# Attention probabilities turned by DMA transposes, attention output held in PSUM over 16 heads, engine loops unrolled

## The chip, the core and the metric

The kernel runs on one core of a Trainium2 chip. The metric is the device time of one execution in microseconds (us); the median of three runs of the kernel before is 296.57 (296.55 to 296.81). The engines are TensorE (PE, with its weight loads as PEld), VectorE (DVE), ScalarE (ACT), GpSimd (POOL) and SyncE (SP), which only issues DMAs.

## What is computed

One transformer layer over x of 4 batches x 256 tokens x 256 values, in float32: attention with 16 heads of width 128 and a causal mask, then a router that mixes in 8 of 64 expert biases. Each half is layer-normed on its way in and on its way out and added to x.

```python
h = layernorm(x)
q, k, v = (einsum('bsd,hed->bhse', h, W) for W in (W_Q, W_K, W_V))
scores = where(causal, -1e9, einsum('bhse,bhme->bhsm', q, k) / sqrt(128))
z = einsum('bhsm,bhme->bhse', softmax(scores), v)
x = x + layernorm(einsum('bhse,hde->bsd', z, W_O))
h = layernorm(x)
p = softmax(h @ router_weight.T + router_bias)
w, idx = top_k(p, 8)
x = x + layernorm(h * sum(w) + einsum('tk,tkh->th', w, expert_bias[idx]))
```

## The kernel before

The work is cut into 64 units, one for each head of each batch (`UNITS`), unit n being head n mod 16 of batch n div 16; a unit is also called a head below. To keep float32 accuracy with float16 matmuls every operand is held as a high and a low float16 part, and each product is the sum of three matmuls (high x high, high x low, low x high; `SPLIT`). The high part is written by ScalarE, the low part by VectorE as the difference.

Within a unit the data goes through these steps. TensorE projects queries and keys (`project_qk`, L959, into `qk_ps`); ScalarE writes `qk_hi` (L514), VectorE `qk_lo` (L764). TensorE multiplies them (`scores`, L928 and L931, into `s_ps`). VectorE adds the mask, negates and finds the maximum (`negate_scores`, L737 and L739). ScalarE takes the exponentials (L504, L506), VectorE inverts the row sums (L773), GpSimd scales `probs` (L418, L420). TensorE transposes the three 128x128 blocks of float32 `probs` into `pT_ps` (`turn_probs`, L944); ScalarE and VectorE split them into `pT_hi` (L496) and `pT_lo` (L756). TensorE multiplies them with the values (`values`, L994 and L997, into `z_ps`), ScalarE and VectorE split z (L554, L804), and TensorE applies the output weights (the lines at L1035, into `o_ps`). The values are projected for two heads at a time (`project_v`, L979), and split on ScalarE (L520) and VectorE (`v_low`, L716) every second unit.

All of this is a software pipeline written out by hand. One unit U on TensorE runs scores of U+1, the transposes of U, project_qk of U+2, the output product of U-1, half a project_v, finishing steps if there are any, and values of U. VectorE runs in its order negate_scores of U+1, z_lo of U-1, probs_low of U, v_low in even units, finishing steps, the inversion of U+1, and qk_lo of U+2; ScalarE runs z_hi, probs_high of U, the exponentials of U+1, qk_hi of U+2, and v_hi in odd units. Each engine executes its own queue in order, and semaphores tie the queues together.

During the first 12 units the weights are still loaded (16 DMAs of 512 KB on the SP queue) and split: GpSimd scales two parts (L405, L407) and subtracts one (L429), ScalarE and VectorE (`weights_low`, L588) do the rest.

The output product is accumulated in `o_ps` over 8 heads; VectorE then adds it to `attn` in SBUF (`add_attention`, L612). Each of the 8 token tiles has finishing steps (`finish`: normalising, router, top-k, mixing, output), which run over 8 units in the order of the tables `STEPS`, on all engines. Six tiles are finished within the stream of units, the last two after it on lanes 1 and 2, partly together with the end of the sixth. Units 16 to 55 run in engine loops (`Fori`) of 8 units; the rest is written out.

## Time and profile before

| | |
|---|---|
| median of three runs | 296.57 us (296.55 to 296.81) |
| profiled execution, span from first to last instruction | 294.6 us |
| TensorE busy | 278.8 us (95%), 2644 matmuls |
| VectorE busy | 224.2 us (76%) |
| ScalarE busy | 186.5 us (63%) |
| GpSimd busy | 131.3 us (45%) |
| DMA queue of SP | 10.65 MB, 9.9% of 16 DMA engines' span |

The profile is of one execution. Its span is taken from the first to the last instruction; the device time holds some 2 us more. An instruction's time runs from its start to its end, so that back-to-back operations overlap: what an engine's queue advances by is the distance between starts. A row of a timeline gives start and length in us, the engine, the line, and the operation with the tile that it writes and those that it reads; in square brackets stands the idle time of the engine just before, and what released it.

### The profile page before, as it was taken

The page shows a single profiled execution, that of the slowest core. Times are in us where ns is not written, and L with a number is a line of the kernel's source. Part 1 is how long each engine was busy: PE and PEld are TensorE (multiplying, and loading weights), DVE is VectorE, ACT ScalarE, POOL GpSimd, SP SyncE. Part 2 cuts the span into 40 slices and gives each one's busy share as a digit, 9 for nine tenths or more (in the row PEclk, how much of TensorE's full clock was granted, in tenths as well). Part 3 has the DMA queues.
Part 4 walks back from the last instruction along what each step waited for, and adds up shares of the span by engine and source line. Part 5 has one row for each costly group of instructions (what it writes and reads, how often), then busy time and mean ns, then how long its engine had stood idle before and what let it go on. Part 6 is the DMA issues. An engine that isn't in the chain of part 4 may idle for free.

```text
span 294.6 us, 8326 instructions
## 1 busy us (share of the span) xinstructions
PE 278.8 (95%) x2644; PEld 246.2 (84%) x2644; DVE 224.2 (76%) x744; ACT 186.5 (63%) x541; POOL 131.3 (45%) x272
## 2 busy tenths in 40 slices
PE   6989999999999999999999999999999999999771
PEld 5767889899998988899898988899898998898560
DVE  4887999996787677776787577776787577776795
ACT  4876778776666566666666566666666576666320
POOL 5699999872224224332244224332244224432055
PEclk9999999999999999999999999999999999999995
DMA  7993300000000000000000000000000000000001
GB/s 261 399 393 123 135 0 2 2 0 3 2 0 3 2 1 2 18 0 0 0 18 0 0 0 0 18 0 0 0 18 0 0 0 0 21 0 2 0 1 53
DMA packets 4947, 10.90 MB, mean 37 GB/s; under 512 B 640, under 2 KB 2880, under 8 KB 4928
## 3 DMA queue, kind: packets, MB, share of 16 engines
q1 hardware_dynamic: 4928, 10.65, 9.9%
q8 instruction: 11, 0.18, 0.3%
q14 instruction: 8, 0.07, 0.1%
HBM read 9.60 MB, written 1.05 MB: 36 GB/s over the span
## 4 chain that ended last, share of the span: by engine, by line
PE 78%; POOL 10%; DVE 6%; issue 4%; ACT 1%; DMA 1%; POOLq 0%; DVEq 0%
PE qk_ps L959 25%; PE o_ps L1035 13%; PE v_ps L979 12%; PE pT_ps L944 7%; PE z_ps L994 6%; PE s_ps L931 6%; PE s_ps L928 3%; PE z_ps L997 3%; POOL probs L420 2%; POOL w_lo L429 2%; POOL probs L418 1%; POOL w_raw L405 1%; PE aux_ps L908 1%; DVE xn L306 1%; POOL w_hi L407 1%
## 5 line engine op out<-in xcount | busy, mean ns | idle before, releaser
L418 POOL TENSOR_SCALAR probs<-probs,inv_sum 128x128 f32<-128x128 f32 x63 | 24.5, 389 | 122.6 <-DVE inv_sum L773 122.6
L959 PE MATMUL qk_ps<-xT_hi,w_hi 128*128 (+1 forms) x252 | 61.9, 273 | 0.4 <-DVE xT_lo L602 0.4
L959 PE MATMUL qk_ps<-xT_lo,w_hi 128*128 (+1 forms) x252 | 61.9, 273 | 0.0
L764 DVE SCALAR_TENSOR_TENSOR qk_lo<-qk_ps,qk_hi 128x512 f16<-128x512 f32 x63 | 43.5, 690 | 12.1 <-ACT qk_hi L514 9.8
L959 PE MATMUL qk_ps<-xT_hi,w_lo 128*128 (+1 forms) x252 | 48.1, 273 | 0.0
L496 ACT ACTIVATE pT_hi<-pT_ps 128x384 f16<-128x384 f32 x64 | 31.4, 491 | 26.1 <-PE pT_ps L944 25.5
L554 ACT ACTIVATE z_hi<-z_ps 128x256 f16<-128x256 f32 x64 | 24.5, 383 | 36.6 <-PE z_ps L997 35.7
L737 DVE CUSTOM_DVE_ANT_0 neg_scores<-s_ps,mask 128x128 f32<-128x128 f32 x64 | 18.6, 290 | 36.4 <-PE s_ps L931 36.3
L514 ACT ACTIVATE qk_hi<-qk_ps 128x512 f16<-128x512 f32 x63 | 36.4, 578 | 3.5 <-PE qk_ps L959 3.5
L1035 PE MATMUL o_ps<-w_hi,z_hi 128*128 (+1 forms) x127 | 34.7, 273 | 2.3 <-DVE z_lo L804 1.7
L756 DVE SCALAR_TENSOR_TENSOR pT_lo<-pT_ps,pT_hi 128x384 f16<-128x384 f32 x64 | 35.1, 549 | 0.9 <-ACT pT_hi L496 0.7
L1035 PE MATMUL o_ps<-w_hi,z_lo 128*128 (+1 forms) x127 | 34.6, 273 | 0.0
L1035 PE MATMUL o_ps<-w_lo,z_hi 128*128 (+1 forms) x127 | 34.6, 273 | 0.0
L944 PE MATMUL pT_ps<-ident,probs 128*128 128x128 f32 x192 | 31.7, 274 | 1.7 <-POOL probs L420 1.7
L979 PE MATMUL v_ps<-w_hi,xT_hi 128*128 (+1 forms) x128 | 31.4, 273 | 0.5 <-DVE w_lo L588 0.5
L420 POOL TENSOR_SCALAR probs<-probs,inv_sum 128x256 f32<-128x256 f32 x63 | 31.6, 502 | 0.0
L506 ACT ACTIVATE probs<-neg_scores,neg_max 128x256 f32<-128x256 f32 x64 | 31.5, 492 | 0.0
L979 PE MATMUL v_ps<-w_lo,xT_hi 128*128 (+1 forms) x128 | 31.4, 273 | 0.0
L520 ACT ACTIVATE v_hi<-v_ps 128x512 f16<-128x512 f32 x32 | 19.1, 596 | 19.3 <-PE v_ps L979 19.3
L959 PEld LDWEIGHTS qk_ps<-xT_hi,w_hi 128*128 (+1 forms) x252 | 24.6, 98 | 4.4 <-issue 2.2
L504 ACT ACTIVATE probs<-neg_scores,neg_max 128x128 f32<-128x128 f32 x64 | 25.7, 401 | 3.6 <-DVE neg_max L739 3.3
L804 DVE SCALAR_TENSOR_TENSOR z_lo<-z_ps,z_hi 128x256 f16<-128x256 f32 x64 | 26.9, 420 | 0.5 <-ACT z_hi L554 0.5
(164 smaller groups left out, 760.5 us busy)
## 6 DMA issues: line engine op xcount, KB each, us to landing
w_raw<-in_weights_dram SPq DMA_DIRECT2D x16, 512.0 KB, 6.2
out_dram<-out_sb SPq DMA_DIRECT2D x8, 128.0 KB, 1.7
x_sb<-in_x_dram SPq DMA_DIRECT2D x3, 256.0 KB, 8.3
x_sb<-in_x_dram SPq DMA_DIRECT2D x2, 128.0 KB, 2.1
rw_sb<-in_router_w_dram SPq DMA_DIRECT2D x1, 64.0 KB, 9.0
eb_sb<-in_expert_b_dram SPq DMA_DIRECT2D x1, 64.0 KB, 8.9
rb_sb<-in_router_b_dram SPq DMA_DIRECT2D x1, 32.0 KB, 8.7
```

Source lines behind the costliest of these rows:

```text
L418: nc.gpsimd.tensor_scalar(probs[:, s, 0:P], probs[:, s, 0:P], inv_sum[:, s, 0:1], P_SCALE, ALU.mult, ALU.mult)
L420: nc.gpsimd.tensor_scalar(probs[:, s, P:3 * P], probs[:, s, P:3 * P], inv_sum[:, s, 1:2], P_SCALE, ALU.mult, ALU.mult).then_inc(probs_scal ...
L496: nc.scalar.activation(pT_hi[:, k % 2, :], pT_ps[:, 0:3 * P], ACT.Copy).then_inc(pT_hi_done, 1)
L506: nc.scalar.activation(probs[:, s, P:3 * P], neg_scores[:, s, P:3 * P], ACT.Exp, bias=neg_max[:, s, 1:2], scale=-1.0, accum_out=row_sum[:, ...
L514: nc.scalar.activation(qk_hi[:, k % 2, :], qk_bank(t, k)[:, :], ACT.Copy, scale=QKV_DOWN).then_inc(qk_hi_done, 1)
L756: nc.vector.scalar_tensor_tensor(out=pT_lo[:, k % 2, :], in0=pT_ps[:, 0:3 * P], scalar=1.0, in1=pT_hi[:, k % 2, :], op0=ALU.mult, op1=ALU. ...
L764: nc.vector.scalar_tensor_tensor(out=qk_lo[:, k % 2, :], in0=qk_bank(t, k)[:, :], scalar=QKV_DOWN, in1=qk_hi[:, k % 2, :], op0=ALU.mult, o ...
L804: nc.vector.scalar_tensor_tensor(out=z_lo[:, (k + 1) % 2, :], in0=z_ps[:, 0:SEQ], scalar=Z_DOWN, in1=z_hi[:, (k + 1) % 2, :], op0=ALU.mult ...
L944: last = nc.tensor.transpose(pT_ps[:, n * P:(n + 1) * P], probs[:, k % 2, n * P:(n + 1) * P], ident[:, :])
L959: last = nc.tensor.matmul(qk_bank(t, k)[:, part * SEQ:(part + 1) * SEQ], w[i][:, h, base + c * P:base + (c + 1) * P], xT[j][:, c, cols], s ...
L979: last = nc.tensor.matmul(v_ps[(k // 2 + 1) % 2][:, a * 2 * DH:(a + 1) * 2 * DH], xT[i][:, c, bass.ds(b * SEQ + a * P, P)], w[j][:, bass.d ...
L1035: last = nc.tensor.matmul(dst, z[i][:, s, a * P:(a + 1) * P], w[j][:, h, OW:OW + D], start=(n == 0 and (ends or (k == 1 and a == 0))), sto ...
```

## The change

The transposes of `probs` leave TensorE for units 0 to 62. ScalarE and VectorE now split the scaled `probs` before the turn, into `p_split` (float16, high and low), and the SP queue issues one DMA transpose for the high part and one for the low part of each unit, 128x384 float16 each, into one of four slots (`TURNS`) of `pT`. `values` of unit U-1 now stands where that of U stood, one unit later, and waits for the two DMAs; z and the output product follow one unit later too. The last unit still turns on TensorE, into `qk_ps`.

The PSUM bank `pT_ps` is used as a second bank for the attention output: `o_ps` has two banks, and a batch's output is accumulated over all its 16 heads in one of them. `attn`, its clearing on GpSimd and `add_attention` are gone; the statistics and the normalisation read PSUM. The tables of finishing steps start at units 18, 25, 34, 41, 50 and 57, seven units a tile, and all of the sixth tile's steps lie within the units.

All engine loops are written out, so counts are constants and the waits that went with registers are gone. On the SP queue, weight loads 10 to 15 and the stores of tiles 0 to 4 stand between the transposes of the units.

```diff
-        pT_hi = sb("pT_hi", [P, 2, 3 * P], F16)
-        pT_lo = sb("pT_lo", [P, 2, 3 * P], F16)
+        p_split = sb("p_split", [P, TURNS, 2, 3 * P], F16)
+        pT = sb("pT", [P, TURNS, 2 * 3, P], F16)
-        attn = sb("attn", [P, TILES, D], F32)
-        pT_ps = pb("pT_ps")
-        o_ps = pb("o_ps")
+        o_ps = [pb("o_ps0"), pb("o_ps1")]
...
+        FINISH_FROM = {b * HEADS + HEADS + 2 + a * 7: 2 * b + a for b in range(B - 1) for a in range(2)}
...
+            load_weights(STAGE)
+            load_weights(STAGE + 1)
+            for U in range(UNITS - 1):
+                if exists(U - TURNS):
+                    sp.wait_ge(z_summed, U - TURNS + 1)
+                sp.wait_ge(probs_high_done, U + 1)
+                sp.dma_start_transpose(pT[:, U % TURNS, 0:3, :],
+                                       p_split[:, U % TURNS, 0, :]).then_inc(pT_landed[U % TURNS][0], 16)
+                sp.wait_ge(probs_split, U + 1)
+                sp.dma_start_transpose(pT[:, U % TURNS, 3:6, :],
+                                       p_split[:, U % TURNS, 1, :]).then_inc(pT_landed[U % TURNS][1], 16)
+                if STAGE + 2 + U < HEADS:
+                    load_weights(STAGE + 2 + U)
+                e, step = finishing(U - 1)
+                if step == 0 and e > 0:
+                    store(e - 1)
+            for e in range(TILES - 3, TILES):
+                store(e)
...
-            def probs_high(t, k):
-                    act.wait_ge(probs_turned, U + 1)
-                    nc.scalar.activation(pT_hi[:, k % 2, :], pT_ps[:, 0:3 * P], ACT.Copy).then_inc(pT_hi_done, 1)
+            def probs_high(n):
+                    if exists(n - TURNS):
+                        act.wait_ge(pT_landed[n % TURNS][0], 16 * (n // TURNS))
+                    act.wait_ge(probs_scaled, n + 1)
+                    nc.scalar.activation(p_split[:, n % TURNS, 0, :], probs[:, n % 2, :],
+                                         ACT.Copy).then_inc(probs_high_done, 1)
...
-            def add_attention(t):
-                nc.vector.tensor_tensor(tiles, o_ps[:, :].rearrange("p (a d) -> p a d", a=2), tiles,
-                                        ALU.add).then_inc(attn_added, 1)
...
+            def probs_low(n):
+                    if exists(n - TURNS):
+                        dve.wait_ge(pT_landed[n % TURNS][1], 16 * (n // TURNS))
+                    dve.wait_ge(probs_high_done, n + 1)
+                    nc.vector.tensor_tensor(p_split[:, n % TURNS, 1, :], probs[:, n % 2, :],
+                                            p_split[:, n % TURNS, 0, :], ALU.subtract).then_inc(probs_split, 1)
...
+            for U in range(1, UNITS):
+                e, at = finishing(U)
+                negate_scores(U + 1)
+                z_low(U - 2)
+                if U == UNITS - 1:
+                    z_low(U - 1)
+                    last_probs_low()
+                probs_low(U)
+                if U % 2 == 0:
+                    values_low(U // 2)
+                for step in STEPS.get(at, ()):
+                    finish(0, e, step)
+                invert_sums(U + 1)
+                queries_keys_low(U + 2)
...
+            def values(n):
+                    slot = n % TURNS
+                    if n < UNITS - 1:
+                        pe.wait_ge(pT_landed[slot][0], 16 * (n // TURNS + 1))
+                        pe.wait_ge(pT_landed[slot][1], 16 * (n // TURNS + 1))
+                    else:
+                        pe.wait_ge(probs_split, UNITS)
...
+            for U in range(1, UNITS):
+                e, at = finishing(U)
+                scores(U + 1)
+                if STEPS.get(at) == "mix":
+                    finish(0, e, "mix")
+                project_qk(U + 2)
+                attend(U - 2)
+                project_v(U // 2 + 1, U % 2)
...
+                if STEPS.get(at) in ("turn mid", "route", "turn chosen"):
+                    finish(0, e, STEPS[at])
+                values(U - 1)
+            turn_last_probs()
+            attend(UNITS - 2)
+            values(UNITS - 1)
+            attend(UNITS - 1)
```

## Rows read from the trace of the kernel before

**Rows 1.** Two stretches: length, busy us by engine (instructions), granted clock, DMA share, GB/s

```profile
20.00:50.00 30.00, 28.51 (x275) 25.04 (x274) 27.17 (x79) 21.86 (x61) 27.82 (x43) 1.00 0.26 92
100.00:150.00 50.00, 49.90 (x484) 44.42 (x483) 36.13 (x129) 32.23 (x97) 16.72 (x41) 1.00 0.01 3
```

**Rows 2.** Timeline of TensorE: transposes of units 61 and 62, what follows

```profile
267.98 0.49 PE L944 MATMUL pT_ps<-ident,probs 128*128 128x128 f32 x3
268.31 0.27 PE L959 MATMUL qk_ps<-xT_hi,w_hi 128*128 128x256 f16 x1
271.92 0.49 PE L944 MATMUL pT_ps<-ident,probs 128*128 128x128 f32 x3
```

**Rows 3.** Timeline of VectorE in one unit

```profile
131.03 0.29 DVE L737 CUSTOM_DVE_ANT_0 neg_scores<-s_ps,mask 128x128 f32<-128x128 f32 x1 [1.29 <-PE s_ps L931]
131.93 0.55 DVE L756 SCALAR_TENSOR_TENSOR pT_lo<-pT_ps,pT_hi 128x384 f16<-128x384 f32 x1
132.39 0.68 DVE L716 SCALAR_TENSOR_TENSOR v_lo<-v_ps,v_hi 128x512 f16<-128x512 f32 x1
132.99 0.15 DVE L773 RECIPROCAL inv_sum<-row_sum 128x2 f32<-128x2 f32 x1
133.21 0.69 DVE L764 SCALAR_TENSOR_TENSOR qk_lo<-qk_ps,qk_hi 128x512 f16<-128x512 f32 x1
```

**Rows 4.** Timeline of ScalarE in the same unit

```profile
131.71 0.40 ACT L504 ACTIVATE probs<-neg_scores,neg_max 128x128 f32<-128x128 f32 x1
132.60 0.57 ACT L514 ACTIVATE qk_hi<-qk_ps 128x512 f16<-128x512 f32 x1
```

**Rows 5.** Timeline of VectorE at the start

```profile
11.78 0.69 DVE L764 SCALAR_TENSOR_TENSOR qk_lo<-z_ps,qk_hi 128x512 f16<-128x512 f32 x1
13.34 0.29 DVE L737 CUSTOM_DVE_ANT_0 neg_scores<-s_ps,mask 128x128 f32<-128x128 f32 x1 [0.20 <-PE s_ps L931]
```

**Rows 6.** Timelines of GpSimd and VectorE in the weight units

```profile
26.83 1.16 POOL L429 TENSOR_TENSOR w_lo<-w_raw,w_hi 128x512 f16<-128x512 f32 x1
30.35 1.60 POOL L429 TENSOR_TENSOR w_lo<-w_raw,w_hi 128x512 f16<-128x512 f32 x1
...
30.05 0.87 DVE L588 SCALAR_TENSOR_TENSOR w_lo<-w_raw,w_hi 128x512 f16<-128x512 f32 x1
```

**Rows 7.** Timelines of VectorE: neg_scores of units 2, 12 and 63

```profile
18.12 0.28 DVE L737 CUSTOM_DVE_ANT_0 neg_scores<-s_ps,mask 128x128 f32<-128x128 f32 x1
...
61.02 0.28 DVE L737 CUSTOM_DVE_ANT_0 neg_scores<-s_ps,mask 128x128 f32<-128x128 f32 x1
...
272.23 0.29 DVE L737 CUSTOM_DVE_ANT_0 neg_scores<-s_ps,mask 128x128 f32<-128x128 f32 x1 [0.54 <-PE s_ps L931]
```

**Rows 8.** Timelines of VectorE around the "norm attn" of a tile

```profile
118.67 0.29 DVE L737 CUSTOM_DVE_ANT_0 neg_scores<-s_ps,mask 128x128 f32<-128x128 f32 x1 [0.45 <-PE s_ps L931]
...
122.72 0.41 DVE L306 TENSOR_SCALAR attn_n<-attn,mv_attn,rstd_attn 128x256 f32 x1 [1.19 <-POOL rstd_attn L300]
123.05 0.29 DVE L737 CUSTOM_DVE_ANT_0 neg_scores<-s_ps,mask 128x128 f32<-128x128 f32 x1
```

**Rows 9.** Timeline of all engines in a unit with "mix"

```profile
143.46 0.70 PE L908 MATMUL aux_ps<-eb_sb,chosenT 64*128 64x256 f32 x2
144.08 0.28 PE L959 MATMUL qk_ps<-xT_hi,w_hi 128*128 x1
```

**Rows 10.** DMA issues (KB each, median us to landing), and SP's timeline

```profile
out_dram<-out_sb SPq DMA_DIRECT2D x8, 128.0 KB, 1.7
x_sb<-in_x_dram SPq DMA_DIRECT2D x2, 128.0 KB, 2.1
...
0.73 0.40 SPq L311 DMA_DIRECT2D x_sb<-in_x_dram  x1
```

**Rows 11.** Timelines of VectorE and GpSimd in the tail

```profile
279.31 0.43 DVE L280 BATCH_NORM_STATS2 bn_attn<-attn 128x6 f32<-128x256 f32 x1
...
288.97 0.73 POOL L392 TENSOR_TENSOR out_sb<-y_n,x_mid 128x256 f32<-128x256 f32 x1
```

## What I expect of the change, before seeing it run

> **What bounds the kernel now.** First I asked each stage how busy its engines are [rows 1]. From 100 to 150 us TensorE is busy 49.90 of 50 us; VectorE has 36.13, ScalarE 32.23 and GpSimd 16.72. From 20 to 50 us, while the weights are still split, TensorE has 28.51 of 30, but GpSimd 27.82 and VectorE 27.17: three engines are nearly full there. A cut in TensorE's work therefore counts in the long stage and hardly in the first one.
>
> Then TensorE's order in a head [rows 2]. The three transposes start at 267.98, the next matmul at 268.31, so they take 0.33 us of its stream (the 0.49 is latency); a plain head, transpose to transpose, takes 271.92 - 267.98 = 3.94. Without them TensorE needs 3.94 - 0.33 = 3.61.
>
> Then what stands beside TensorE. scores of a head cannot start before that head's qk_lo, which closes a loop over two other engines. From the start of neg_scores to the first exponential: 131.71 - 131.03 = 0.68. From there ScalarE runs both exponentials and then qk_hi: 132.60 - 131.71 = 0.89. qk_lo starts 133.21 - 132.60 = 0.61 later and lasts 0.69 [rows 3, 4]. The last link, end of qk_lo to scores to the next neg_scores, shows where TensorE stood waiting, early on: qk_lo ends at 12.47, neg_scores starts at 13.34, so 0.87 [rows 5]. Sum: 0.68 + 0.89 + 0.61 + 0.69 + 0.87 = **3.74 us**. Today the loop is hidden under 3.94. Its ScalarE order (probs_high, exponentials, queries_keys_high) and its VectorE order are the same after the change.
>
> **The change part by part.** *Steady heads.* The transposes' 0.33 goes, but the loop ends last at 3.74: I count 3.94 - 3.74 = 0.20 a head. VectorE does not lengthen it: probs_low is 132.39 - 131.93 = 0.46 of its queue today; subtracting from SBUF instead of PSUM, with as many columns, I leave it at 0.46 (w_lo, two SBUF inputs and 512 columns, takes up to 0.87 [rows 6]; three quarters of that is 0.65, so between 0.46 and 0.65). In heads with v_lo (0.60) the queue still reaches the inversion at 132.99 and waits for qk_hi until 133.21, so 0.2 is spare. Before, the neg_scores of heads 12 and 63 start at 61.02 and 272.23 [rows 7]: 211.2 us = 51 x 3.94 + 10.3, the 10.3 being the finishing steps of six tiles. After: 51 x 3.74 = 190.7.
>
> *Finishing steps.* These are no longer hidden by TensorE either. "norm attn" waits on VectorE for GpSimd's pow; neg_scores, qk_lo and all that follows is queued behind it. attn_n starts at 122.72 after 1.19 idle, and the head lasts 123.05 - 118.67 = 4.38 today [rows 8]; I keep 4.38, 0.64 over 3.74. "mix" on TensorE takes 144.08 - 143.46 = 0.62 [rows 9] and now also waits some 0.3 for chosenT behind z_hi: 0.76 over the loop's slack of 0.13. I allow 0.4 for the router matmuls and the turn of x_mid, and 0.24 for "choose". A tile costs 2.05. The new schedule starts every second tile in an even head, where v_lo (0.60) stands ahead of its steps on VectorE: 1.0 more for three tiles. Six tiles less what falls behind head 63, plus 0.5 for the last token tiles: 14.7. So this stage takes 190.7 + 14.7 = 205.4 against 211.2: **-5.8**. Bounds: -9 (even heads cost nothing, mix as today) to -2 (the 0.65 above in heads with v_lo).
>
> *Weight heads, neg_scores 2 to 12: 18.12 to 61.02 [rows 7], 4.29 each.* TensorE's 0.33 buys little beside a GpSimd that is 27.82 / 30 = 93% busy, 3.98 a head, and probs_low becomes an operation with two SBUF inputs, as w_lo is. Under w_lo GpSimd's subtraction takes 1.60 instead of 1.16 [rows 6]. For 384 of 512 columns that is 0.75 x 0.44 = 0.33 a head. 3.98 + 0.33 is 4.31 if GpSimd's present gaps of 0.31 close, 4.62 if they stay; many stand between its own dependent steps, and I take 4.42: **+1.3** over ten heads. Bounds: -3.1 (nothing collides and the gaps close) to +3.3. The Trainium skill (SBUF — State Buffer, section Who interferes with whom) says that VectorE and GpSimd contend for one pair of ports, the second one to issue blocked wholly until the first is done. By it the whole 0.46 of probs_low could fall on GpSimd, an estimate of +2.6 in place of +1.3; the 0.44 above agrees with it.
>
> *The transposes on DMA.* Nothing in this trace transposes by DMA. The nearest rows: 128 KB to DRAM lands 1.7 us after issue, 128 KB in 2.1, and the SP queue spends 0.40 on an issue [rows 10]; a transpose here moves 96 KB. Lower end: 1.7, overlapping. Upper end by these rows: 2.1 each, one after the other, 4.2 a head. I take 2.1, overlapping. SP is in order, so "low" is queued behind "high", and weight loads 10 to 15 and the stores behind both; the next user of each is heads away. Two waits decide. Latency: probs_low ends 1.36 after neg_scores and values reads its result one head later, about 4.6 us on, so landing in 2.1 is covered; without that cover every microsecond over 4.6 goes into each head. Pace: two must pass SP and the rings in 3.74.
>
> *Costed at nothing:* the clearing of attn (GpSimd waits for weights just then), the eight additions of o_ps (VectorE has a quarter of the stage free; if it were not, 0.6 each, as v_lo [rows 3], which has as many columns), and the engine loops, whose branches can cost only what the mix head holds.
>
> *Tail.* Now neg_scores 63 is at 272.23 and the span ends at 294.62: 22.4 us, and the attention statistics start at 279.31, 7.1 after [rows 7, 11]. After the change the last head still turns on TensorE, but behind values(62), which needs head 62's DMA (probs_low + 0.4 + 2.1 = 3.9 after neg_scores 63) and the chosenT copy and mix of tile 5 (until 4.2, counting VectorE's and ScalarE's steps of head 63 in their order). From there: attend 0.66, values 0.49, turns 0.33, the two copies of the turned block 1.25, values 0.5, z_hi and z_lo 0.95, attend 0.86 give 9.3 to 9.4: +2.3. Tile 5's mix rstd and output stand ahead of the attention rstd on GpSimd: +0.75. In return GpSimd's out_sb (288.97, 0.73 [rows 11]) no longer stands before the last mix rstd: -0.85. Sum **+2.2**, bounds 0 to +4.
>
> **How the numbers follow.** The profiled span is 294.6, the median of the runs 296.57; the difference, 1.95, I take as lying around the span. 294.6 - 5.8 + 1.3 + 2.2 = 292.3 of span, so **294.3 us**, a gain of 0.8%. About 0.2% is what a measurement of this kernel can tell from no change: faster means under 296.0, slower over 297.2. The case's own range, by its bounds, is 290.0 to 298.0.
>
> **The rivals.**
> *The DMA pair sets the head (slower).* If two transposes take longer than 3.74, or one lands later than 4.6, TensorE waits in values at every head. With 2.1 each in series: (4.2 - 3.74) x 51 = 23.5, so 318; it decides from 3.74 a pair on, and has no upper end in these rows. For it: two small dependent transfers a head, one queue. Against it: 0.40 an issue leaves the queue free for most of a head, and the slots give a transpose a head of cover. Chance 0.22. The Trainium skill (VectorE: DVE Perf Modes, section The three transpose paths) gives 1309 ns for a 128x128 block by DMA, 390 by TensorE. By that figure, if the six blocks of a head did not overlap, a pair would take 7.85 us, and the time, by an estimate from it, 294 + 63 x 4.1 = 553; if most of it is a fixed latency, nothing changes.
> *The full TensorE gain shows.* If the loop of 3.74 shortens (the links overlap where this trace shows them end to end), TensorE bounds at 3.61: 51 x 0.13 = 6.6 more, 287.7. For it: ScalarE's first exponential follows pT_hi directly today, so 0.68 may not be its least. Against it: neg_max itself is ready no sooner. Chance 0.10.
> *VectorE and GpSimd collide for more than is gained.* Weight heads at +3.3 and the long stage at -2: 294.6 + 3.3 - 2 + 2.2 + 1.95 = 300.1. It turns slower once heads 2 to 12 lose more than the long stage gains less the tail. For it: GpSimd has 0.31 of room a head there. Against it: only ten heads. Chance 0.12.
>
> The forecast has 0.56: of it 0.44 faster, 0.07 within 0.2%, 0.05 slower. With the rivals: faster 0.44 + 0.10 = 0.54; within 0.01 more = 0.08; slower 0.05 + 0.22 + 0.11 = 0.38. The range runs from 289.5 to 318: it leaves out most of the full-gain rival (0.08) and the half of the DMA rival beyond its price (0.11).
>
> **What would show it.** Neg_scores to neg_scores 3.7 in plain heads of 65 to 75 us, TensorE idle about 0.1 a head before scores, the releaser being VectorE's qk_lo: the loop. Idle before the first z_ps matmul with a DMA as releaser: the DMA rival. 3.6 a head and no idle: the full gain. Heads 2 to 12 at 4.4, GpSimd's operations stretched under probs_low: the collision. The statistics starting 9.3 after the last neg_scores: the tail. I am wrong if transposing DMAs land later than 4.6 or cost SP more than 1.87 each, which no row here excludes.

## The result and the profile after

The changed kernel takes 293.17 us (median of four runs, 292.82 to 293.8) beside 296.69 for the kernel before on the same chip: a ratio of 0.9886, interval 0.987 to 0.9903. The profiled span is 291.0 us; 292.3 was forecast. Each experiment below was measured beside the kernel before, which took 296.45 to 296.76 in those sets.

The profile page, busy time by engine and the chain of work that ended last (its share by engine), both of the changed kernel; in the chain of the kernel before PE had 78%, POOL 10% and DVE 6%:

```profile
PE 263.6 (91%) x2455; PEld 225.6 (78%) x2455; DVE 222.0 (76%) x734; ACT 185.4 (64%) x541; POOL 131.2 (45%) x271
...
PE 53%; DVE 18%; POOL 15%; issue 5%; ACT 4%; DMA 4%; POOLq 0%; SPq 0%; DVEq 0%; ACTq 0%
```

TensorE has 15.2 us less to do, and the span fell by 3.6. The chain says who took over: VectorE and GpSimd together 33% of it, DMA 4%. The windows, with the columns of [rows 1]:

```profile
20.00:50.00 30.00, 26.65 (x242) 22.21 (x242) 26.74 (x75) 21.45 (x60) 28.31 (x42) 0.94 0.66 155
100.00:150.00 50.00, 48.70 (x471) 42.40 (x469) 37.24 (x132) 33.23 (x100) 18.56 (x43) 1.00 0.26 54
```

In the long stage TensorE now idles 1.3 of 50 us where it had 0.1; in the weight heads GpSimd is busier than before. The three neg_scores that part the stages, on VectorE's timeline, answer to [rows 7]; the last row, the first attention statistics of the tail, answers to [rows 11]:

```profile
18.77 0.28 DVE L680 CUSTOM_DVE_ANT_0 neg_scores<-s_ps,mask 128x128 f32<-128x128 f32 x1
62.37 0.27 DVE L680 CUSTOM_DVE_ANT_0 neg_scores<-s_ps,mask 128x128 f32<-128x128 f32 x1
266.45 0.29 DVE L680 CUSTOM_DVE_ANT_0 neg_scores<-s_ps,mask 128x128 f32<-128x128 f32 x1 [0.31 <-PE s_ps L864]
276.16 0.43 DVE L251 BATCH_NORM_STATS2 bn_attn<-o_ps 128x6 f32<-128x256 f32 x1 [0.92 <-PE o_ps L939]
```

| part of the span, us | before | forecast | after |
|---|---|---|---|
| to neg_scores 2 | 18.1 | 18.1 | 18.8 |
| weight heads 2 to 12 | 42.9 | 44.2 | 43.6 |
| heads 12 to 63: 51 plain heads | 200.9 (3.94 each) | 190.7 (3.74) | 185.1 (3.63) |
| the same stage: finishing steps and the rest | 10.3 | 14.7 | 19.0 |
| from neg_scores 63 to the end | 22.4 | 24.6 | 24.6 |

So the total hides two misses that nearly cancel: plain heads gained 5.6 us more than forecast, and the rest of that stage took 4.3 back. The first row's 0.7 lies within the spread of single executions: norm_late below, with the same start, has 18.2. The experiments are about these two, and then about the DMA and GpSimd. "A head" is the distance between two neg_scores, and head n runs from neg_scores n to the next; VectorE's unit n - 1 begins with it.

### The profile page after: what moved, and what is told of

It is laid out like the page before. It is cut to its first block, busy times and chain, and to the rows that moved or that the text cites. A ratio compares the mean times of both kernels' runs of the same rounds, so it can differ in the third digit from the quotient of the medians.

```text
span 291.0 us, 7004 instructions
## 1 busy us (share of the span) xinstructions
PE 263.6 (91%) x2455; PEld 225.6 (78%) x2455; DVE 222.0 (76%) x734; ACT 185.4 (64%) x541; POOL 131.2 (45%) x271
## 3 DMA queue, kind: packets, MB, share of 16 engines
HBM read 9.60 MB, written 1.05 MB: 37 GB/s over the span
## 4 chain that ended last, share of the span: by engine, by line
PE 53%; DVE 18%; POOL 15%; issue 5%; ACT 4%; DMA 4%; POOLq 0%; SPq 0%; DVEq 0%; ACTq 0%
PE qk_ps L879 17%; PE o_ps L939 10%; PE v_ps L896 9%; PE s_ps L864 5%; PE z_ps L915 4%; PE s_ps L861 3%; DVE qk_lo L723 3%; PE z_ps L918 2%; POOL probs L397 2%; POOL w_lo L404 2%; DMA pT<-p_split 2%; DVE z_lo L689 2%; DVE w_lo L564 2%; DVE neg_scores L680 2%; POOL probs L395 2%
## 5 line engine op out<-in xcount | busy, mean ns | idle before, releaser
L879 PE MATMUL qk_ps<-xT_hi,w_hi 128*128 128x256 f16 x252 | 62.6, 275 | 0.9 <-DVE xT_lo L578 0.9
L879 PE MATMUL qk_ps<-xT_lo,w_hi 128*128 128x256 f16 x252 | 62.6, 275 | 0.0
L879 PE MATMUL qk_ps<-xT_hi,w_lo 128*128 128x256 f16 x252 | 48.6, 275 | 0.0
L464 ACT ACTIVATE z_hi<-z_ps 128x256 f16<-128x256 f32 x64 | 24.5, 383 | 33.5 <-PE z_ps L918 32.1
L939 PE MATMUL o_ps<-w_hi,z_hi 128*128 128x256 f16 x128 | 35.3, 275 | 8.9 <-DVE z_lo L689 8.7
L709 DVE TENSOR_TENSOR p_split<-probs,p_split 128x384 f16<-128x384 f32 x63 | 36.7, 582 | 1.8 <-ACT p_split L473 1.8
L473 ACT ACTIVATE p_split<-probs 128x384 f16<-128x384 f32 x63 | 32.7, 519 | 6.1 <-POOL probs L397 5.4
L939 PE MATMUL o_ps<-w_lo,z_hi 128*128 128x256 f16 x128 | 35.1, 274 | 0.0
L939 PE MATMUL o_ps<-w_hi,z_lo 128*128 128x256 f16 x128 | 35.0, 273 | 0.0
L896 PE MATMUL v_ps<-w_hi,xT_hi 128*128 128x256 f16 x128 | 31.4, 273 | 0.7 <-DVE w_lo L564 0.7
L896 PE MATMUL v_ps<-w_lo,xT_hi 128*128 128x256 f16 x128 | 31.4, 273 | 0.0
```

The source lines that it names most:

```text
L473: nc.scalar.activation(p_split[:, n % TURNS, 0, :], probs[:, n % 2, :], ACT.Copy).then_inc(probs_high_done, 1)
L709: nc.vector.tensor_tensor(p_split[:, n % TURNS, 1, :], probs[:, n % 2, :], p_split[:, n % TURNS, 0, :], ALU.subtract).then_inc(probs_split, 1)
L879: last = nc.tensor.matmul(qk_bank(n)[:, part * SEQ:(part + 1) * SEQ], w[i][:, h, base + c * P:base + (c + 1) * P], xT[j][:, c, cols], star ...
L896: last = nc.tensor.matmul(v_ps[G % 2][:, a * 2 * DH:(a + 1) * 2 * DH], xT[i][:, c, b * SEQ + a * P:b * SEQ + (a + 1) * P], w[j][:, h:h + 2 ...
L939: last = nc.tensor.matmul(o_ps[b % 2][:, a * D:(a + 1) * D], z[i][:, n % 2, a * P:(a + 1) * P], w[j][:, h, OW:OW + D], start=(m == 0 and h ...
```

## Experiments: why a plain head is 3.63 and not 3.74

The forecast had a loop of 3.74 us over VectorE, ScalarE and scores. In the changed kernel its links are the forecast's except for the last. VectorE, then TensorE, in a plain head of the changed kernel:

```profile
148.65 0.69 DVE L723 SCALAR_TENSOR_TENSOR qk_lo<-qk_ps,qk_hi 128x512 f16<-128x512 f32 x1
150.10 0.29 DVE L680 CUSTOM_DVE_ANT_0 neg_scores<-s_ps,mask 128x128 f32<-128x128 f32 x1 [0.76 <-PE s_ps L864]
```

```profile
149.40 0.23 PE L861 MATMUL s_ps<-qk_hi 128*128 128x128 f16 x1
...
149.79 0.27 PE L864 MATMUL s_ps<-qk_hi,qk_lo 128*128 128x256 f16 x1
```

qk_lo ends at 149.34, scores follows at 149.40, neg_scores at 150.10: 0.76 in all, where [rows 5] gave 0.87. The suspect is a part that the forecast costed at nothing: neg_scores had two waits, one for the mask (satisfied since the first microseconds) and one for scores; with the loops the first went.

**two_waits** puts it back:

```diff
-                    if n == 0:
-                        dve.wait_ge(consts_ready, 3)
+                    dve.wait_ge(consts_ready, 3)
                     dve.wait_ge(scores_ready, n + 1)
```

> The changed kernel with one thing put back: every neg_scores again waits for the mask's semaphore (consts_ready, long satisfied) ahead of scores_ready, as the kernel before did. Theory A: the second wait is what made the last link of the loop 0.87 in the kernel before (scores start to neg_scores 0.80 to 0.81) and 0.76 now (0.70). Then scores to neg_scores goes back to 0.80, the loop to 3.74, and a plain head from 3.63 to 3.74: 51 x 0.11 = 5.6 us, so about 298.8 us and neg_scores 12 to 63 in 209.7 instead of 204.1. Theory B: a wait that is long satisfied costs nothing, and the link shortened because TensorE's queue has no transposes behind scores: plain heads stay at 3.63, 293.2 within 0.6 us.

Measured: 296.98 us, ratio to before 1.0015 (0.9994 to 1.0036). Plain heads are 3.73 to 3.75, heads 12 to 63 take 207.8. VectorE and TensorE in one of its plain heads:

```profile
150.37 0.69 DVE L722 SCALAR_TENSOR_TENSOR qk_lo<-qk_ps,qk_hi 128x512 f16<-128x512 f32 x1
151.93 0.29 DVE L679 CUSTOM_DVE_ANT_0 neg_scores<-s_ps,mask 128x128 f32<-128x128 f32 x1 [0.87 <-PE s_ps L863]
```

```profile
151.12 0.23 PE L860 MATMUL s_ps<-qk_hi 128*128 128x128 f16 x1
...
151.51 0.27 PE L863 MATMUL s_ps<-qk_hi,qk_lo 128*128 128x256 f16 x1
```

The last link is 0.87 again, and the loop is the forecast's 3.74. The last scores matmul ends at 151.78; neg_scores starts 0.15 after it, 0.04 in the changed kernel (149.79 + 0.27 = 150.06, then 150.10). Theory A holds. The stage grew by 3.7 and not 5.6, because heads with finishing steps hide all or part of the 0.11 (4.97 stays, 4.00 becomes 4.05). With this wait in place the whole change gains nothing that can be measured.

**before_no_loops** is the other half: the kernel before with its loops written out, its waits left as they were.

```diff
-            with eng.Fori(2, LAST) as t:
+            for t in range(2, LAST):
...
```

> The kernel before with its engine loops (heads 16 to 55) written out, so that no register counts and no branches are left in them; its TensorE transposes, its waits and its schedule of the finishing steps stay. Theory A: the loops' branches and register steps are hidden beside other work but for the head of the mix: 0 to 2 us less, 295 to 296.7 us, plain heads still 3.94. Theory B: the loops were a cost in every head: the whole gain of 3.5 us shows here, about 293. Theory C: written-out code takes longer to fetch: slower than 296.7.

Measured: 296.6 us, ratio 1.0 (0.9991 to 1.001). Plain heads are 3.94; the mix head of every tile is still 4.67. Neither theory B nor C: the loops cost nothing here. The heads with the additions to attn take 3.94 too, so these were hidden, as forecast.

**before_one_wait** takes, in addition, the mask's wait out of neg_scores in the kernel before.

```diff
-                    dve.wait_ge(consts_ready, 3)
+                    if U == -1:
+                        dve.wait_ge(consts_ready, 3)
...
```

> The kernel before with its loops written out (which alone gave 296.6) and every neg_scores but the first waiting for scores_ready alone: the wait that two_waits put into the changed kernel is taken out of the kernel before. Theory A: the wait's 0.11 a head counts only where the loop over VectorE and ScalarE bounds the head; here TensorE sets 3.94 with its transposes, so plain heads stay at 3.94 and the time at 296.5 within 0.6 us, the loop's slack alone grows from 0.20 to 0.31. Theory B: the wait costs VectorE's queue in every head, whichever kernel: heads fall to 3.83, 291 us, and the DMA transposes have then brought little.

Measured: 296.68 us, ratio 0.9994 (0.9974 to 1.0014). Theory A: plain heads stay at 3.94. One sort of head moves: the one after "norm attn", where VectorE comes late and TensorE waits for its qk_lo, goes from 3.73 or 3.74 in before_no_loops to 3.62 or 3.63. That is the loop itself, seen bare in the kernel before: 3.74 with the wait, 3.63 without.

The four kernels make a square. TensorE transposes with two waits 296.6, with one 296.7; DMA transposes with two waits 297.0, with one 293.2. Neither edit gains in the time alone; together they gain 3.5. For the wait alone the reason is that TensorE's 3.94 hides the loop. For the change alone it is another: its plain heads do fall, from 3.94 to 3.74 in two_waits, 10.2 us over 51 heads, but the rest of that stage (17.1 for 10.0 in before_no_loops), the weight heads (44.0 for 42.8) and the tail (24.6 for 22.5) take that back. The wait's 0.11 then decides the sign. The change's corners hold all of the change; the second bank for the attention output and the new schedule were not run without the DMA transposes.

## Experiments: why the finishing steps cost 19 us and not 14.7

A tile whose steps begin in an odd unit now runs through heads of 4.89, 3.62, 3.83, 4.00, 3.63, 3.86 and 4.42 us. Over 3.63 that is 2.85, where 2.05 was forecast. Mix (0.79, forecast 0.76) and choose (0.23, forecast 0.24) are as forecast; route and turn cost 0.57 for 0.4, the first head 1.26 for 0.64. A tile whose steps begin in an even unit costs 3.2, forecast 3.05. Not all of the 19 us are steps. Head 12 alone holds 1.3: it takes 4.91 and has no finishing step, but the last weight's w_lo on VectorE, issued just behind GpSimd's part of the same weight, as these rows of the changed kernel show:

```profile
65.10 1.16 POOL L404 TENSOR_TENSOR w_lo<-w_raw,w_hi 128x512 f16<-128x512 f32 x1
```

```profile
65.14 1.67 DVE L564 SCALAR_TENSOR_TENSOR w_lo<-w_raw,w_hi 128x512 f16<-128x512 f32 x1
```

In the kernel before that head takes 4.11. And a part is only the base: with the loop at the forecast's 3.74, two_waits has 207.8 - 190.7 = 17.1 in this row. So of the 4.3 over the forecast 1.9 is that heads with steps do not pass on the shorter loop, and 2.4 is the forecast's own terms, half of it head 12.

**turns_back** gives TensorE its 0.33 us a head back as work that nobody waits for.

```diff
+                    for m in range(3):
+                        nc.tensor.transpose(v_ps[G % 2][:, a * 2 * DH:a * 2 * DH + P], ident[:, :], ident[:, :])
                     for m, (i, j, c) in enumerate(SPLIT_CHUNKS):
```

> The changed kernel with TensorE's 0.33 us a head put back as work without use: three transposes of a constant, 128x128 each, ahead of the v_ps matmuls of every head; nothing waits for them. Theory A: the finishing steps cost 3.0 us a tile now and 1.7 before because TensorE's 0.33 a head hid a part of them; with the 0.33 back, plain heads are 3.94 to 3.96, a tile costs about 1.7 again, and neg_scores 12 to 63 takes 51 x 3.95 + 6 x 1.7 = 211.7 instead of 204.1: about 301 us, and some 0 to 2 more in the weight heads. Theory B: the tiles cost more because of where the new schedule puts their steps (two in three heads beside v_lo, one tile's output next to the next one's rstd), whatever TensorE does: 51 x 3.95 + 6 x 3.0 = 219.5, about 309 us.

Measured: 305.02 us, ratio 1.0315 (1.0267 to 1.0362), between the two theories. Plain heads are 3.94, heads 12 to 63 take 216.3, so the finishing steps and the rest are 216.3 - 51 x 3.94 = 15.4. By the same sum before_no_loops has 210.9 - 200.9 = 10.0. Of the 9.0 us by which they rose, 3.6 come from the cover that TensorE's transposes gave (19.0 to 15.4). 5.4 stay whatever TensorE does: 0.8 of it is head 12 (4.92 for 4.13), and 2.9 the tiles' first heads, still 4.97 and 4.72 here and 4.37 in before_no_loops; the rest is spread over the tiles' other heads.

What stretches an odd tile's first head, GpSimd and then VectorE, at the tile whose steps begin in unit 25 of the changed kernel:

```profile
120.18 0.73 POOL L375 TENSOR_TENSOR out_sb<-y_n,x_mid 128x256 f32<-128x256 f32 x1
120.89 0.37 POOL L395 TENSOR_SCALAR probs<-probs,inv_sum 128x128 f32<-128x128 f32 x1
121.23 0.48 POOL L397 TENSOR_SCALAR probs<-probs,inv_sum 128x256 f32<-128x256 f32 x1
121.79 0.19 POOL L265 TENSOR_SCALAR var_attn<-mv_attn 128x1 f32<-128x1 f32 x1
122.07 0.55 POOL L267 TENSOR_TENSOR rstd_attn<-var_attn,minus_half 128x1 f32<-128x1 f32 x1
```

```profile
120.14 0.13 DVE L731 RECIPROCAL inv_sum<-row_sum 128x2 f32<-128x2 f32 x1
120.40 0.69 DVE L723 SCALAR_TENSOR_TENSOR qk_lo<-qk_ps,qk_hi 128x512 f16<-128x512 f32 x1
122.65 0.54 DVE L273 TENSOR_SCALAR attn_n<-o_ps,mv_attn,rstd_attn 128x256 f32<-128x256 f32 x1 [1.56 <-POOL rstd_attn L267]
123.11 0.28 DVE L680 CUSTOM_DVE_ANT_0 neg_scores<-s_ps,mask 128x128 f32<-128x128 f32 x1
```

The row sums are inverted at 120.27, but GpSimd is at out_sb of the tile before until 120.9; its scaling, then the rstd, follow late, and VectorE stands 1.56 us before attn_n with neg_scores behind it. Seven heads a tile, one tile after the other, put these two next to each other; eight a tile did not.

**odd_eight** changes one table:

```diff
-        FINISH_FROM = {b * HEADS + HEADS + 2 + a * 7: 2 * b + a for b in range(B - 1) for a in range(2)}
+        FINISH_FROM = {19: 0, 27: 1, 35: 2, 43: 3, 50: 4, 57: 5}
```

> The changed kernel with the tiles' finishing steps begun in heads 19, 27, 35, 43, 50 and 57 instead of 18, 25, 34, 41, 50 and 57: four of the six now begin in an odd head, and those at 27 and 43 have one head between them and the tile before. Theory A: a tile's first head costs 4.9 to 5.0 because v_lo stands ahead of its steps in even heads and because in odd heads the tile before runs its mix rstd and output on GpSimd just ahead of the rstd; with neither, these four heads take about 4.4, as in the kernel before (4.38): 4 x 0.5 = 2 us less, 291.2 us. Theory B: neither matters, the first head costs VectorE's wait for GpSimd's two small operations wherever it lies: 4.9 in all six, 293.2 within 0.5 us.

Measured: 290.85 us, ratio 0.9804 (0.9743 to 0.9865); heads 12 to 63 take 201.4, 2.7 less. The four tiles' first heads are 4.38, as forecast, though in part by chance: VectorE's stand is 1.05 where it was 1.19 before, and attn_n, which now reads PSUM, takes 0.54 for 0.41. The two tiles that kept their places have 4.98 and 4.91. So the start in an even unit, beside v_lo, costs the first head 0.60 and the whole tile 0.88 (28.63 for 27.75 over its seven heads; 1.0 was forecast), the neighbouring tile costs an odd one 0.51 (nothing was forecast). VectorE's stand before attn_n, in the tile that begins in unit 27:

```profile
128.86 0.54 DVE L273 TENSOR_SCALAR attn_n<-o_ps,mv_attn,rstd_attn 128x256 f32<-128x256 f32 x1 [1.05 <-POOL rstd_attn L267]
```

**norm_late** takes the wait itself away from the head's end:

```diff
-            STEPS = {0: ("attn stats", "attn moments"), 2: ("norm mid",), 4: ("logits", "negate max"),
+            STEPS = {0: ("attn stats", "attn moments"), 1: ("norm attn",), 2: ("norm mid",), 4: ("logits", "negate max"),
...
-            STEPS_AT_END = {0: ("norm attn",), 1: ("mid stats", "mid moments"), 4: ("top", "strike"),
+            STEPS_AT_END = {1: ("mid stats", "mid moments"), 4: ("top", "strike"),
```

> The changed kernel with one VectorE step moved: norm attn (attn_n, which waits for GpSimd's rstd_attn) goes from the end of a tile's first head to the middle of its second, after probs_low. Theory A: VectorE's wait for rstd_attn (1.2 to 1.6 us, with the next neg_scores, z_lo and probs_low queued behind it) is what makes the first head of a tile 4.9 to 5.0 instead of 3.63. Then that head falls to about 3.9 (attn statistics stay in it) and its second rises to about 3.8: 6 x 0.9 = 5 us less, about 288 us. Theory B: the wait only moves on: mid stats at the end of the second head waits for the residual of GpSimd, and that head rises from 3.62 to 4.5 or more: 293 within 1 us.

Measured: 287.51 us, ratio 0.9707 (0.9674 to 0.974). First heads fall from 4.97 to 4.00 and from 4.89 to 3.63, second heads are 3.63 and 3.92. VectorE no longer waits for the rstd:

```profile
93.62 0.29 DVE L680 CUSTOM_DVE_ANT_0 neg_scores<-s_ps,mask 128x128 f32<-128x128 f32 x1 [0.76 <-PE s_ps L864]
...
94.98 0.54 DVE L273 TENSOR_SCALAR attn_n<-o_ps,mv_attn,rstd_attn 128x256 f32<-128x256 f32 x1
```

GpSimd's rstd_attn had ended at 94.10; attn_n runs at 94.98 without a stand. Theory A: 5.7 us for one step moved, more than the whole change had brought. The same move in the kernel before was not run.

**norm_mix** adds the move of TensorE's mix:

```diff
-                if STEPS.get(at) == "mix":
-                    finish(0, e, "mix")
                 project_qk(U + 2)
+                if STEPS.get(at) == "mix":
+                    finish(0, e, "mix")
```

> The changed kernel with norm attn in the second head of a tile (as in norm_late, 287.5 us) and, in addition, the mix matmul on TensorE after that head's qk_ps matmuls instead of ahead of them. Theory A: TensorE waits in the mix head for ScalarE's copy of the chosen experts with its whole queue behind it, 0.8 to 0.9 a tile over a plain head (4.42 to 4.56): 6 x 0.6 = 3.6 us less, about 284 us. Theory B: VectorE's mix then waits as long for the later matmul, and qk_lo behind it: 287.5 within 0.6 us.

Measured: 286.11 us, ratio 0.9634 (0.9616 to 0.9652). The mix head goes from 4.42 (odd tiles) and 4.56 (even) to 4.34: 0.15 a tile, not 0.6, and heads 12 to 63 gain 0.8 us in the profiled executions. Theory A was too large: of the 0.71 that the head still has over 3.63, the matmul itself holds TensorE for 0.63 (0.62 before, [rows 9]). TensorE, in norm_mix:

```profile
114.07 0.70 PE L848 MATMUL aux_ps<-eb_sb,chosenT 64*128 64x256 f32 x2
114.70 0.28 PE L939 MATMUL o_ps<-w_hi,z_hi 128*128 128x256 f16 x1
```

## Experiments: the DMA transposes and their cover

SP's queue in a plain stretch of the changed kernel (second column: how long SP is at the issue), and the DMA view's line with the median time from issue to landing, which answers to [rows 10]:

```profile
146.84 1.18 SPq L310 DMA_TRANSPOSE pT<-p_split  x1
148.06 1.26 SPq L313 DMA_TRANSPOSE pT<-p_split  x1
```

```profile
pT<-p_split SPq DMA_TRANSPOSE x126, 2.4
```

A landing of 2.4 (2.1 taken), and 1.18 to 1.26 an issue, three times the 0.40 that the forecast leaned on. Both are inside its limits (4.6 to land, 1.87 an issue); a few single ones are not (four of the 126 take 4.6 to 6.1 to land, five issues 2.0 to 2.7). The next two kernels go past them in every head: one takes the cover away, the other doubles the transposes.

**same_head** removes the cover: the values of a head in the head that turns it.

```diff
-                z_high(U - 2)
+                z_high(U - 1)
...
-                z_low(U - 2)
+                z_low(U - 1)
...
-                attend(U - 2)
+                attend(U - 1)
...
-                values(U - 1)
+                if U < UNITS - 1:
+                    values(U)
...
```

> The changed kernel with the head of cover taken from the DMA transposes: values(U) runs in head U, the head in which the block is turned, instead of the next one, and z_high, z_low and attend follow one head later instead of two. Theory A: latency decides, as the forecast said: from neg_scores of a head to the end of probs_low is 1.45, the issue 0.14, the landing 2.4, values 0.5, scores to neg_scores 0.70: 5.2 to 5.3 in place of 3.63. 51 x 1.65 = 84 us, less the 19 of the finishing steps that then hide, plus some 10 in the weight heads: about 365 us, TensorE idle before z_ps with the DMA as releaser in every head. Theory B: the landing is not what the head waits for (the transposes are quicker than their record says, or TensorE's other work moves into the gap): under 310 us.

Measured, in a single run: 382.7 us. Plain heads are 5.23 to 5.27, as theory A said; the sum came out some 18 us low, mainly since the finishing steps hid only 12 of their 19 us, and the tail (29.4 for 24.6) and the way to neg_scores 2 (22.9 for 18.8) grew too. SP and TensorE in one head:

```profile
207.65 1.26 SPq L313 DMA_TRANSPOSE pT<-p_split  x1
```

```profile
210.18 0.38 PE L913 MATMUL z_ps<-pT,v_hi 128*128 128x256 f16 x2 [1.54 <-DMA pT<-p_split]
```

From the second issue to the matmul it is 2.53 us, and for 1.54 of them TensorE has nothing else to do. Over the kernel TensorE stands 90.0 us before this matmul; the trace names the DMA as releaser in 10 heads (18.8 us) and none in 51 (71.2 us), where theory A expected the DMA in every head. One head of distance in the schedule is worth some 90 us.

**double_dma** issues every transpose twice, the second time into a tensor that nothing reads; values waits for all four landings.

```diff
+                sp.dma_start_transpose(pT_again[:, U % TURNS, 0:3, :],
+                                       p_split[:, U % TURNS, 0, :]).then_inc(pT_landed[U % TURNS][0], 16)
...
```

> The changed kernel with every transpose issued twice in a row, the second one into a tensor that nothing reads; slots are reused only when both have landed. Theory A: SP's queue holds 1.18 and 1.25 us for a pair now, so four take 4.86 a head, over the 3.63 of the head: heads go to 4.9, the finishing steps hide under that: 51 x 4.9 = 250 instead of 204 in that stage, about 340 us. The point from which the DMA sets the head is then one pair of 3.63, and the change runs at two thirds of it (2.43). Theory B: the queue's time is no pace (the next transpose is taken in while the one before runs elsewhere): heads stay at 3.63, under 298 us.

Measured, in a single run: 390.2 us. SP's queue over one head and into the next:

```profile
199.64 1.20 SPq L311 DMA_TRANSPOSE pT<-p_split  x1
200.88 1.26 SPq L313 DMA_TRANSPOSE pT_again<-p_split  x1
202.19 1.26 SPq L316 DMA_TRANSPOSE pT<-p_split  x1
203.49 1.26 SPq L318 DMA_TRANSPOSE pT_again<-p_split  x1
204.84 1.20 SPq L311 DMA_TRANSPOSE pT<-p_split  x1
...
207.39 2.01 SPq L316 DMA_TRANSPOSE pT<-p_split  x1
```

SP is hardly ever free, and the head is what the queue takes: 5.1 to 5.3 in 24 of the 51 heads from 12 on, 5.5 on average, since some issues take 2.0 and more, as the last row does. Theory A in its mechanism: a transpose holds the queue 1.24 to 1.35 us from start to start. Its sum of 340 was 50 us low: the stage took 281.7 and not 250, the weight heads, which it left out, 57.7 for 43.6, and the tail 29.8 for 24.6. So SP's transposes can set the head, as the forecast's first rival had it; the change's pair takes 2.5 of 3.63 a head.

In the changed kernel TensorE waited for the transposes once: for head 0's pair, which landed 6.1 and 5.1 us after issue, while weight loads 8 and 9, 1 MB issued before them, were still moving. values of head 0 stands in TensorE's queue ahead of the scores of head 3. TensorE in that head, VectorE's qk_lo for the same scores, and the windows before and after (columns of [rows 1]):

```profile
22.39 0.38 PE L915 MATMUL z_ps<-pT,v_hi 128*128 128x256 f16 x2 [2.36 <-DMA pT<-p_split]
...
22.89 0.22 PE L861 MATMUL s_ps<-qk_hi 128*128 128x128 f16 x1
```

```profile
20.93 0.69 DVE L723 SCALAR_TENSOR_TENSOR qk_lo<-qk_ps,qk_hi 128x512 f16<-128x512 f32 x1
```

```profile
18.00:22.00 4.00, 2.03 (x18) 1.57 (x17) 4.00 (x9) 2.47 (x7) 4.00 (x6) 1.00 1.27 233
22.00:25.00 3.00, 2.61 (x19) 2.06 (x20) 2.21 (x9) 1.34 (x5) 2.83 (x5) 0.70 1.04 295
25.00:28.00 3.00, 3.00 (x23) 2.39 (x21) 1.95 (x5) 1.55 (x4) 2.91 (x6) 0.73 0.65 149
23.50:26.50 3.00, 3.00 (x16) 2.12 (x14) 2.13 (x8) 1.53 (x6) 2.74 (x6) 0.50 0.85 229
28.00:31.00 3.00, 3.00 (x33) 2.70 (x31) 2.82 (x9) 2.25 (x7) 2.10 (x4) 1.00 0.55 182
```

After the idle 2.36 us TensorE's granted clock is 0.70 and 0.73 in two windows of three microseconds: from 23.5 to 26.5 it is 0.50, the lower of its two levels (1.2 GHz for 2.4), while it works all the time. Both have a price. qk_lo had ended at 21.62, and the scores start at 22.89: 1.27 us later, where a plain head has 0.06. And the twelve qk_ps matmuls of head 3 take 2.6 us at the lower clock for 1.3 in a plain head. Heads 2 and 3 together take 10.1 us here and 9.0 in the kernel before; heads 4 to 11 did not grow (33.5 for 33.9). Not all of it reaches the end of the stage: in turns_back the stall is 1.61 us, the clock stays at 1.00 and heads 2 and 3 take 8.3, but heads 4 to 11 then 34.8, together 43.1 for 43.6.

## Experiments: the weight heads

**psum_low** lets VectorE's probs_low read a PSUM bank in heads 0 to 12, so that one of its inputs no longer comes from SBUF.

```diff
+                    src = o_ps[1][:, 0:3 * P] if n < 13 else probs[:, n % 2, :]
-                    nc.vector.tensor_tensor(p_split[:, n % TURNS, 1, :], probs[:, n % 2, :],
+                    nc.vector.tensor_tensor(p_split[:, n % TURNS, 1, :], src,
...
+            nc.vector.memset(o_ps[1][:, :], 0.0)
```

> The changed kernel with probs_low of heads 0 to 12 reading its first input from PSUM (a cleared bank, so that the low half of the probabilities is wrong in these heads) instead of SBUF; p_split high stays the other input. Theory A: two SBUF inputs on VectorE collide with GpSimd, which is near full in the weight heads: neg_scores 2 to 12 goes from 43.6 back to 42.3 (the 1.3 of the forecast), about 292 us, with GpSimd's 128x512 operations (823 and 770 ns on average over the kernel, up to 1.14 us) shorter under it. Theory B: GpSimd is the bound there with or without it (its own scaling of the weights and the tokens' rstd): 43.6 and 293.2 within 0.5 us.

Measured: 294.0 us (292.82 to 294.74), ratio to before 0.9915 (0.9889 to 0.9942): no gain in the time. Neg_scores 2 to 12 takes 42.8 instead of 43.6. The instructions show the collision. GpSimd and VectorE in the changed kernel, then VectorE's forms of probs_low (minimum, median, maximum in ns) in the changed kernel and in psum_low:

```profile
19.30 1.15 POOL L404 TENSOR_TENSOR w_lo<-w_raw,w_hi 128x512 f16<-128x512 f32 x1
```

```profile
19.33 1.53 DVE L709 TENSOR_TENSOR p_split<-probs,p_split 128x384 f16<-128x384 f32 x1
```

```profile
L709 DVE TENSOR_TENSOR p_split<-probs,p_split x63: 542/549/1534, 15.9 to 267.3; 128x384 f16<-128x384 f32 x63
```

```profile
L710 DVE TENSOR_TENSOR p_split<-o_ps,p_split x13: 541/548/558, 15.8 to 67.1; 128x384 f16<-128x384 f32 x13
```

probs_low starts 0.03 after GpSimd's subtraction and ends 0.41 after it: it stood for almost all of it. The Trainium skill (SBUF — State Buffer, section Who interferes with whom) has the second to issue wait for the first; these rows agree. With the PSUM input the maximum falls from 1534 to 558 ns, and GpSimd's busy time in 20 to 50 us from 28.31 to 26.86:

```profile
20.00:50.00 30.00, 26.98 (x246) 22.79 (x246) 26.59 (x78) 21.41 (x61) 26.86 (x42) 0.94 0.57 155
```

So the collision is shown. Its price is 0.8 us in one profiled execution each, beside 1.3 forecast; kernels whose edits leave this stage alone take 43.6 to 44.3 there, so 42.8 is outside their spread by about its width. The time of the runs does not show it: in psum_low's profiled execution the tail took 25.3 for 24.6, and its span is within 0.4 us of the changed kernel's. The size stays open.

**norm_mix_act_loads** goes on from norm_mix: GpSimd's scaling of the v and o weights to ScalarE, and two weight loads behind head 0's transposes.

```diff
-            load_weights(STAGE)
-            load_weights(STAGE + 1)
...
+                if U == 0:
+                    load_weights(STAGE)
+                    load_weights(STAGE + 1)
...
-                    nc.gpsimd.tensor_scalar(w_raw[:, h % STAGE, VW:WCOLS], w_raw[:, h % STAGE, VW:WCOLS], W_SCALE,
-                                            1.0, ALU.mult, ALU.mult).then_inc(vo_weights_scaled, 1)
...
+                    nc.scalar.activation(w_raw[:, h % STAGE, VW:WCOLS], w_raw[:, h % STAGE, VW:WCOLS],
+                                         ACT.Copy, scale=W_SCALE).then_inc(vo_weights_high, 1)
...
```

> norm_mix (286.1 us) with two more moves outside the long stage: the scaling of the v and o weights in place (128x512, 0.80 us on GpSimd in the weight heads) goes to ScalarE behind its w_hi, and weight loads 8 and 9 are issued behind head 0's transposes instead of ahead of them. Theory A: GpSimd bounds the weight heads (busy over 4.2 of 4.4 a head), VectorE follows near 3.9: neg_scores 2 to 12 falls from 44.2 to about 40; and head 0's transposes, which landed 6.1 us after their issue in place of 2.4, no longer wait in the rings behind 1 MB of weights: up to 2.6 us less before head 2. Together 3 to 6 us: 280 to 283 us. Theory B: VectorE (89% busy there) and ScalarE's longer order take the place of GpSimd: 286 within 1 us.

Measured: 285.13 us, ratio 0.9598 (0.9549 to 0.9648). Its interval touches norm_mix's, so the step between the two is not settled. The window (columns of [rows 1]) shows what is fullest there now:

```profile
20.00:50.00 30.00, 25.94 (x247) 21.78 (x248) 27.36 (x80) 24.49 (x68) 23.26 (x35) 1.00 0.70 188
```

Against the changed kernel GpSimd fell by 5 us, and VectorE, at 27.36 of 30, took its place; neg_scores 2 to 12 came to 42.4, not 40. The late transposes only moved: values of head 0 now waits 0.94 us, but head 1's pair stands behind three weight loads and makes TensorE wait there.

```profile
20.69 0.38 PE L916 MATMUL z_ps<-pT,v_hi 128*128 128x256 f16 x2 [0.94 <-DMA pT<-p_split]
...
27.29 0.38 PE L916 MATMUL z_ps<-pT,v_hi 128*128 128x256 f16 x2 [1.37 <-DMA pT<-p_split]
```

The wait moved with the loads, so they are its cause, and 2.6 us were not to be had by this move: heads 2 and 3 still take 10.0. This kernel is the fastest here: 4.0% under the kernel before, of which the change itself is 1.1%.

## Why the prediction came out as it did

The forecast was 294.3 us, the runs gave 293.17, and faster was its likeliest sign. Point by point:

- *TensorE's 0.33.* Right: without the transposes plain heads are 3.63, where the loop and TensorE's 3.61 are too close to tell apart, and putting 0.33 back made them 3.94.
- *The loop of 3.74.* Right as a loop, with the last link mis-sized for the changed kernel: 0.87 held a second wait, whose 0.11 went with the loops. "Engine loops costed at nothing" was the step that failed. The loops did cost nothing; the waits beside them did not, once the loop over the engines mattered. The rival "full TensorE gain" thus came true in the plain heads, by a link that it did not name (it doubted the 0.68, which stayed), but not in the time (287.7): the rest of the stage took it back.
- *Finishing steps, 14.7.* Measured 19.0 over a plain head of 3.63, and 17.1 over the forecast's own 3.74 (two_waits), so 1.9 of the miss is the loop's again. The failed term among the steps is "I keep 4.38" for the first head of an odd tile: 4.89, since seven heads a tile puts the output of the tile before on GpSimd just ahead. odd_eight gave the 4.38 back. The even start's 1.0 was about right (0.88). Head 12, 1.3 over a plain head, was in no term.
- *Weight heads, +1.3.* Measured +0.7, but not by this sum. Heads 2 and 3 grew by 1.15, with the late first pair and the clock behind it, which the forecast had at nothing; heads 4 to 11 fell by 0.45. That the collision exists is shown; how the 0.7 divides between it (42.8 without, in psum_low) and the first pair (43.1 with less of its stall, in turns_back) stays open, and that the total came near is luck.
- *DMA.* 2.1 landing was 2.4, SP 0.40 was 1.2. probs_low ends 1.45 after neg_scores by [rows 3], not 1.36, which the cover hid. Landing and issue were called open, and but for a few transposes, the first pairs above all, the limits of 4.6 and 3.74 held; beyond them a plain head cost what was worked out. The estimate of 553 us from the Trainium skill (VectorE: DVE Perf Modes, section The three transpose paths, 1309 ns a block) falls: three blocks hold the queue some 1.3 us, 0.43 each. What was missed is the first pair, queued behind weights.
- *Tail, +2.2.* Right: 24.6 - 22.4. Statistics start 9.7 after neg_scores 63, forecast 9.3 to 9.4 (its own terms add up to 9.2).
- *The case's own range.* 290.0 to 298.0 is called "by its bounds", but the bounds as stated add up to 284.5 and 301.9.

The total was right within 0.4% with two terms wrong by 5.6 and 4.3 of opposite sign. That part is luck: with the loop that the forecast counted on, as two_waits has it, the answer is 297.0, "no change", and not 294.3.

## What to carry to other kernels

When a loop over several engines is nearly as long as the busiest engine's work, cutting that work alone gains only the difference, and cutting the loop alone gains nothing; count the waits inside the loop, satisfied ones too, and take both down together. Work removed from the bound engine also takes away the cover of every occasional step beside it, so price these steps against the new head and look at what now stands next to them. Price the first use of a new transfer by itself too, beside what is still loading then. A step that waits for another engine belongs where the queue behind it is not the critical one: one line moved brought more than the whole change.

## What the runs showed of the hardware

- A wait that had long been satisfied cost VectorE 0.11 us between the end of the last scores matmul and the start of neg_scores (0.15 against 0.04), on a path where nothing hid it.
- A DMA transpose of 128x384 float16 holds SP 1.18 to 1.26 us (now and then 2.0 to 2.7), a plain DMA 0.40 [rows 10]; it lands after 2.4 us in the median, and up to 6.1 us behind weight loads.
- After a stall of 2.36 us that ended at 22.39, TensorE's granted clock was 0.50 from 23.5 to 26.5 us and 1.00 from 27.0 on.
- A VectorE subtraction with two SBUF inputs (128x384) took 1.53 us beside a GpSimd subtraction issued 0.03 us earlier, 0.55 in the median; with one input from PSUM it took at most 0.56.
